# The other half's normalised rows turned by DMA instead of TensorE

### What does this kernel compute?

```python
xn = layernorm(x)
h = relu(xn @ gate_w1.T + gate_b1)
g = (h @ gate_w2.T + gate_b2).mean(axis=1)          # (batch, 8)
mW1 = W1 + einsum('be,efh->bfh', g, TW1)            # W2, b1 and b2 likewise
out = gelu(xn @ mW1.T + mb1) @ mW2.T + mb2
x + window_attention(xn) + out
```

### Which lines change?

For the 16 row tiles of the other half (n = 16 to 31) the eight TensorE transposes and the ScalarE copy are replaced by one transposing DMA transfer each (`dma_start_transpose`, 128 x 1024 bf16, 256 KB, SBUF to SBUF), issued by ScalarE after the relu of the first four output tiles of the block before. The gate's blocks 4 to 7 wait for their four transfers; a row buffer that held a tile of the other half is written again only when its transfer has landed. The last transposition (the 16 rows before the own half) stays on TensorE and is now number 16.

```diff
--- before.py
+++ after.py
@@ -163,6 +163,7 @@
     d_c2, d_id, v_one, a_gc = sem("d_c2"), sem("d_id"), sem("v_one"), sem("a_gc")
     d_x0 = [sem("d_x0_%d" % i) for i in range(2)]
     d_gw = [sem("d_gw%d" % i) for i in range(8)]
+    d_tr = [sem("d_tr%d" % i) for i in range(8)]
     d_w = [sem("d_w%d" % i) for i in range(3)]
     d_yd = [sem("d_yd%d" % i) for i in range(2)]
     d_xo = [sem("d_xo%d" % i) for i in range(2)]
@@ -196,6 +197,9 @@
         if j < 279:
             return 8 * (j // 9) + max(j % 9, 1)
         return 248 + 8 * ((j - 279) // 9) + max((j - 279) % 9, 1)
+
+    def turned(n):
+        return d_tr[n % 8], 16 * ((n - 16) // 8 + 1)
 
     def sync_prog(sync):
         for t in range(2):
@@ -273,7 +277,7 @@
         def transposes(n):
             if n >= 2:
                 tensor.wait_ge(a_tp, n - 1)
-            if n < 32:
+            if n < 16:
                 tensor.wait_ge(v_xn, n + 1)
                 for kt in range(8):
                     mm = tensor.transpose(tpb[n % 2][:, kt, :], xnr[:, n % 8, kt * 128:(kt + 1) * 128],
@@ -289,7 +293,11 @@
         for n in range(4):
             transposes(n)
         for b in range(8):
-            tensor.wait_ge(a_tp, 4 * b + 4)
+            if b < 4:
+                tensor.wait_ge(a_tp, 4 * b + 4)
+            else:
+                for n in range(4 * b, 4 * b + 4):
+                    tensor.wait_ge(*turned(n))
             if b == 7:
                 tensor.wait_ge(d_c2, 64)
             for ot in range(8):
@@ -304,10 +312,10 @@
                     mm = tensor.matmul(bank[n % 4], gw1[:, ot, kt, :], rhs,
                                        start=(kt == 0), stop=(kt == 7))
                 mm.then_inc(t_gm, 1)
-                if ot in SPOT[b > 0] and b < 7:
+                if ot in SPOT[b > 0] and b < 3:
                     transposes(4 * (b + 1) + SPOT[b > 0].index(ot))
                 if ot == 0 and b == 7:
-                    transposes(32)
+                    transposes(16)
 
         def unit(key):
             n = UN[key]
@@ -404,7 +412,7 @@
                 scores(i - 1, 1)
             if i == 0:
                 tensor.wait_ge(d_w[1], 16)
-                tensor.wait_ge(a_tp, 33)
+                tensor.wait_ge(a_tp, 17)
             if i < NCH:
                 proj(i, 0, "K", wk, q0, qn + WIN)
                 sumsq(i, 0)
@@ -554,8 +562,10 @@
             vector.wait_ge(a_rs, band + 1)
             for t in range(2):
                 n = 2 * band + t
-                if n >= 8:
+                if 8 <= n < 24:
                     vector.wait_ge(t_tp, n - 7)
+                elif n >= 24:
+                    vector.wait_ge(*turned(n - 8))
                 vector.tensor_scalar(xnr[:, n % 8, :], xb[:, t * D:(t + 1) * D],
                                      lnst[:, s0 + 24 + 2 * t:s0 + 25 + 2 * t],
                                      lnst[:, s0 + 30 + t:s0 + 31 + t],
@@ -708,15 +718,17 @@
             if n < 16:
                 scalar.activation(xnT3[:, :, WIN + n * 128:WIN + (n + 1) * 128], tpb[n % 2],
                                   AF.Copy).then_inc(a_tp, 1)
-            elif n < 32:
-                b = n // 4
-                if b >= 6:
-                    scalar.wait_ge(t_gm, 8 * (b - 1))
-                scalar.activation(xoh[:, b % 2, :, (n % 4) * 128:(n % 4 + 1) * 128], tpb[n % 2],
-                                  AF.Copy).then_inc(a_tp, 1)
             else:
                 scalar.activation(xnT3[:, :, 0:WIN], tpb[n % 2][:, :, 0:WIN],
                                   AF.Copy).then_inc(a_tp, 1)
+
+        def turn(n):
+            b = n // 4
+            scalar.wait_ge(v_xn, n + 1)
+            if b >= 6:
+                scalar.wait_ge(t_gm, 8 * (b - 1))
+            scalar.dma_start_transpose(out=xoh[:, b % 2, :, (n % 4) * 128:(n % 4 + 1) * 128],
+                                       in_=xnr[:, n % 8, :]).then_inc(d_tr[n % 8], 16)
 
         def gcast(ot):
             scalar.wait_ge(d_gw[ot], 16)
@@ -748,10 +760,12 @@
                     scalar.dma_start(out=cb[:, 0:1920], in_=ap["cb"][:, 0:1920]).then_inc(d_c2, 16)
                     scalar.dma_start(out=onesbf, in_=ap["cb"][:, 2048:2176]).then_inc(d_c2, 16)
                     scalar.dma_start(out=acc[0:WIN, 0:D], in_=ap["xh"]).then_inc(d_c2, 16)
-                if ot in SPOT[b > 0] and b < 7:
+                if ot in SPOT[b > 0] and b < 3:
                     put(4 * (b + 1) + SPOT[b > 0].index(ot))
+                if ot < 4 and 3 <= b < 7:
+                    turn(4 * (b + 1) + ot)
                 if ot == 0 and b == 7:
-                    put(32)
+                    put(16)
 
         last = NCH - 1
 
```

### What did one profiled run look like?

The page is one execution under the profiler, slowest core; times in us unless marked ns, Lnnn a source line. Parts: engine busy times, 40 slices in busy tenths (PEclk is TensorE's granted clock), DMA queues, the critical chain, the costliest instruction groups (busy, mean ns, idle before and its releaser), DMA issues.

```text
span 1177.0 us, 15147 instructions; the slowest of 8 cores (1154.5 to 1177.0 us)
## 1 busy us (share of the span) xinstructions
PE 920.8 (78%) x5362; PEld 508.0 (43%) x5362; DVE 781.0 (66%) x550; ACT 383.5 (33%) x995; POOL 15.3 (1%) x26
## 2 busy tenths in 40 slices
PE   3999998888888887999999986947566472657557
PEld 2455476667776663444444432413222130223222
DVE  3846079888888889666666633756474755746574
ACT  4766546666666665433333310000000000000000
POOL 0000000000000000000000000000000000000000
PEclk9999999888899998999999997978778686978779
DMA  9898749999999999999999999999999999999996
GB/s 279 278 221 216 254 144 291 325 326 315 328 314 319 315 327 312 327 331 324 336 335 340 325 334 316 303 321 326 301 341 324 323 317 324 291 333 326 305 289 226
DMA packets 54937, 358.42 MB, mean 305 GB/s; under 512 B 6512, under 2 KB 6672, under 8 KB 16592
## 3 DMA queue, kind: packets, MB, share of 16 engines
q1 hardware_dynamic: 46512, 324.03, 83.6%
q0 software_dynamic: 2992, 16.78, 6.5%
q10 hardware_dynamic: 5360, 16.65, 4.3%
HBM read 353.25 MB, written 12.58 MB: 311 GB/s over the span
## 4 chain that ended last, share of the span: by engine, by line
DMA 58%; DVE 21%; PE 12%; issue 7%; ACT 1%; DVEq 0%; SPq 0%; ACTq 0%
DMA ring_s<-ws 55%; DVE acc_s L532 14%; PE bank L304 9%; DVE Z_s L532 4%; DMA ring_s<-wl 2%; PE bank L435 1%; PE bank L279 1%; DVE nmax_s L607 1%; PE bank L503 1%; DVE lnst_s L546 1%; DMA ring_s<-x 1%; DVE Z_s L627 1%; ACT Z_s L799 0%; DVE Z_s L559 0%; ACT xnT_s L709 0%
## 5 line engine op out<-in xcount | busy, mean ns | idle before, releaser
L532 DVE SCALAR_TENSOR_TENSOR acc_s<-ring_s,gbc_s,acc_s 128x2048 f32<-128x2048 f32 (+1 forms) x194 | 443.3, 2285 | 186.8 <-DMA ring_s<-ws 177.2
L483 PE MATMUL bank<-Z_s 128*128 128x512 bf16 x992 | 237.7, 405 | 163.3 <-DVE Z_s L532 162.4
L483 PEld LDWEIGHTS bank<-Z_s 128*128 128x128 bf16 x992 | 101.2, 103 | 299.5 <-issue 197.8
L435 PE MATMUL bank<-xnT_s,Z_s 128*128 128x512 bf16 x1024 | 227.3, 385 | 2.4 <-ACT Z_s L856 2.4
L435 PEld LDWEIGHTS bank<-xnT_s,Z_s 128*128 128x128 bf16 x1024 | 101.2, 99 | 125.6 <-issue 9.0
L532 DVE SCALAR_TENSOR_TENSOR acc_s<-ring_s,gbc_s 128x2048 f32<-128x2048 f32 (+1 forms) x33 | 75.4, 2286 | 102.0 <-DMA ring_s<-ws 98.7
L856 ACT ACTIVATE Z_s<-bank,cf_s 128x512 bf16<-128x512 f32 x128 | 87.7, 687 | 129.4 <-PE bank L435 129.4
L326 PE MATMUL bank<-xnT_s,Z_s 128*128 128x208 bf16 (+3 forms) x1280 | 121.6, 254 | 0.8 <-ACT Z_s L778 0.7
L326 PEld LDWEIGHTS bank<-xnT_s,Z_s 128*128 128x128 bf16 x1280 | 116.0, 98 | 1.5 <-issue 1.2
L376 PE MATMUL bank<-Z_s,xnT_s 128*120 128x512 bf16 (+1 forms) x320 | 89.7, 438 | 11.3 <-ACT Z_s L778 11.3
L532 DVE SCALAR_TENSOR_TENSOR Z_s<-ring_s,gbc_s,acc_s 128x2048 bf16<-128x2048 f32 (+1 forms) x33 | 75.4, 2285 | 14.2 <-DMA ring_s<-ws 11.7
(11 more groups left out here) (69 smaller groups left out, 569.8 us busy)
## 6 DMA issues: line engine op xcount, KB each, us to landing
ring_s<-ws SPq DMA_DIRECT2D x275, 1024.0 KB, 10.3
ring_s<-x SPq DMA_DIRECT2D x15, 1024.0 KB, 16.3
ring_s<-wl SPq DMA_DIRECT2D x18, 512.0 KB, 6.1
Z_s<-gw SPq DMA_DIRECT2D x8, 512.0 KB, 15.5
Z_s<-ws SPq DMA_DIRECT2D x4, 1024.0 KB, 21.4
xnT_s<-yd POOLq DMA_DIRECT2D x1, 4096.0 KB, 22.8
yd<-Z_s POOLq DMA_DIRECT2D x9, 416.0 KB, 9.3
cb_s<-xoT ACTq DMA_DIRECT2D x7, 512.0 KB, 16.2
```

The lines of the kernel that those rows point to most:

```text
L435: mm = tensor.matmul(ps, m1v[g % SLOTS][:, kt, ft * 128:(ft + 1) * 128], xnT3[:, kt, WIN + tb * 512:WIN + (tb + 1) * 512], start=(kt == 0) ...
L483: mm = tensor.matmul(ps, m2v[k % 2][:, ft, :], u[:, 16 * half + ft, tb * 512:(tb + 1) * 512], start=(half == 0 and ft == 0), stop=(half == ...
L532: vector.scalar_tensor_tensor(dst, slot(k)[:, w], gbc[:, e:e + 1], slot(k - 1)[:, w] if e == 0 else acc[:, w], op0=ALU.mult, op1=ALU.add). ...
```

### How fast was the old version?

| | |
|---|---|
| median of 3 runs | 1175.79 us |
| the profiled execution's own time | 1178.89 us |
| its span (slowest core, core 7) | 1177.0 us |
| PE, DVE, ACT busy | 78%, 66%, 33% |
| DMA moved | 358.42 MB, mean 305 GB/s |
| chain that ended last | DMA 58% (`ring_s<-ws` 55%), DVE 21%, PE 12% |
| transposes L279, PE | 256 matmuls, 219 ns at the median |

### Did it help?

The kernel now needs 2.8% more time.

The changed kernel took 1221.23 us (median of 4 runs, 1201.84 to 1230.58), the kernel before beside it 1176.64 us. In some of these executions the cores of one die were granted a lower clock than the others; the comparison leaves those out, and gives 1.0279 times the time of before, 95% interval 1.0155 to 1.0403: some 33 us more. The profiled execution took 1201.84 us.

What follows compares the result with a forecast made beforehand. TensorE's matmuls bound the gate from 60 to 151 us, then the weight stream; the 7.2 us saved are used up and some 5 us of DMA time delay the weights, giving 1180 us, 8 times in 10 between 1166 and 1215.

Steps and rivals of the forecast that it cites:

- the sum: Whole kernel: the 7.2 us saved on TensorE are used up, some 5 us of DMA time delay the weights.
- Each group of transposes holds TensorE for 0.45 us, 7.2 us in all: TensorE in the gate, 60 to 151 us: removing 16 groups of eight transposes, 0.45 us each, saves 7.2 us.
- Turning the last band takes some 6 us more, and the gate ends near 150, as now: End of the gate: last band normalised at about 130 us, turning some 6, last block 14, so near 150.
- The engines' idle time takes most of the 24 us of DMA time: DMA engines up to the first refill: 19.4 us idle take most of the sixteen transfers' 24; some 5 delay weights.
- If a turned transfer holds all engines for 5 us, about 1236 us: Strongest way to a clear loss: sixteen transfers take 80 us, 60 beyond the idle time; slower by over 2%: 0.28.

### Why the prediction held the time but not the reason

**The main cause.** The rows of the other half now reach the gate's next block through a transfer that is issued about 7 us before the block starts (in the run with plain copies the fourth copy goes out at 82.56 us, and the matmuls before it end at 89.27) and lands some 20 us after its issue, because two 2 MB weight loads that GpSimd issues (wk and wv) are at the same DMA engines. TensorE, which had no gap in this stretch, then stands idle for 41 us in all (on the slowest core; waiting for landings, or for a ScalarE that is held in the issue of a transfer), and the gate's result comes at 191.17 us in place of 153.25. Three runs show it for plain copies. With plain copies in place of the turned transfers the kernel still took 1.0176 times the time of before and the gate's result came at 182.63 us; with the same copies and the two GpSimd loads put behind the gate's seventh block it took 0.9988 times, and the result came at 154.62 us. So 28.0 of the 29.4 us that plain copies lose go with the two loads. And with the same number of such copies added to the kernel before, where no block of the gate waits for them, it took 1.0006 times: there the traffic cost nothing at the end; the wait for its landing does. For the turned transfers themselves the same cause is argued, not shown: in the changed kernel (core 5) the two long holds of ScalarE begin 7.2 and 1.1 us behind the issue of the two loads and end at 96.78 and 133.39 us, close to the loads' landing (71.30 + 21.2 = 92.5 and 110.33 + 25.4 = 135.7 us).

**What was forecast.** 1180 us, between 1166 and 1215, and most likely within 2% of before. The comparison gives 1.0279 x 1176.64 = 1209 us: inside the range, but with a loss of 33 us where the sum had about 5, and beyond the 2%. That the range held is luck: it was wide enough for a loss that the sum did not contain.

**"Each group of transposes holds TensorE for 0.45 us, 7.2 us in all": right, and lost in the rest.** The 16 groups are gone: 64 matmuls of the gate in a row now take 13.97 us, where 64 with their four groups took 4 x 3.9 = 15.6 us.

**"Turning the last band takes some 6 us more, and the gate ends near 150, as now": this step failed.** It took one landing time for a transfer and added it once. The median landing was indeed 6.0 us, but a block needs the last of four, and beside the load of wv that one landed 25.95 us after its issue (111.43 us, core 5). The last band, forecast to be normalised at about 130 us, was so at 151.60, and from there to the landing of its last transfer (174.00 + 4.78 = 178.78 us) 27.2 us passed in place of 6. The trace of the kernel before could have warned: GpSimd's loads of wk and wv took 20.8 and 21.5 us to land and were issued at 70.8 and 100.3 us (core 5), just where the transfers for the first blocks of the other half go. The prediction charged DMA time as if it were spent anywhere in the stretch; a transfer with a reader 7 us away is charged by its latency.

**"The engines' idle time takes most of the 24 us of DMA time": right, but not what counted.** The sixteen turned transfers took 6.7% of 1200.0 us less the 4.3% of 1177.0 us that their queue had before, 80.4 - 50.6 = 29.8 us of the 16 engines, against the 24 assumed as twice the time of plain traffic. No row stood behind that factor; measured, it was 2.8 (29.8 us against 10.8 for plain copies). The DMA engines still stood idle from 180 to 200 us, with all prefetched weights landed, and as many plain copies of 256 KB, added to the kernel before with no block of the gate waiting for them, left its time at 1.0006. With plain copies of 8 KB in place of the turned transfers, nearly all of those bytes taken away, the kernel still took 1.0134 times the time of before.

**"If a turned transfer holds all engines for 5 us, about 1236 us": not what happened.** A turned transfer took 29.8 / 16 = 1.9 us of all engines. The loss came from waiting, in a form that the forecast didn't name.

**What the turned form adds.** The changed kernel's gate is 191.17 - 182.63 = 8.5 us later than that with plain copies. Its trace shows three issues that held ScalarE for 18.27, 21.96 and 11.92 us, where no plain copy's issue took over 1.02 us in any run; while held, ScalarE evacuates no PSUM bank and computes no statistics of rows, so the last band is normalised at 151.60 us in place of 114.49. The hold may for the most part be the same wait seen from the issuing side, since without it TensorE waits for the landing; no run shows that. Whether the 8.5 us are the hold, the greater DMA time or the packets was not told apart, and a turned transfer with the GpSimd loads out of its way was not tried.

**What the Trainium skill says of it.** The Trainium skill says, in "DMA: Bandwidth & Descriptors", section "Issuing engines are not separate DMA queues", that transfers of all issuing engines run on the same 16 DMA engines and interleave; this case agrees: copies on ScalarE's queue landed 21.13 and 20.24 us after issue beside GpSimd's loads, 8.05 and 6.82 us without them. The Trainium skill, same page, section "Queues, rings and completion order", has each DMA engine take turns among its queues packet by packet; that would fit that 8 KB copies, which have as many packets as those of 256 KB (57240 on the profile's page of either run), land as late, but no run here varied the packets alone.

### What carries over to other kernels?

When work moves from an engine to a DMA transfer, charge its landing time under the traffic of that stretch, and set it against the time from issue to first use; a transfer that nothing waits for can cost nothing (1.0006 here), and a plain copy of the same size with a reader 7 us behind it cost 1.8%. Before moving it, look at which other queues load at that time: here two loads that were needed only after the gate made the difference, and moving them took the whole loss of the plain copies away. Issue order on an engine that also drains PSUM matters too: an issue that doesn't return stops everything behind it on that engine.

### What did the runs show of the hardware?

- The issue of a turned transfer took 1.23 us on ScalarE's queue where it was not held, that of a plain copy of the same size 0.47 us; on all eight cores of the changed kernel single issues of turned transfers lasted 8 to 24 us while other queues were loading.
- A turned transfer of 256 KB made (22256 - 5360) / 16 = 1056 packets on its queue (5360 is the queue's count before), a plain copy (7664 - 5360) / 16 = 144. The sixteen plain copies took 5.1% of 1203.6 us less 50.6 us, 10.8 us of the 16 engines; the turned ones 29.8 us, 2.8 times as long. The Trainium skill, "Advanced Engine Details and Errata", section "X-Bar Transpose (TRN2)", has turned transfers as fast as plain ones; here they were not, and the measurement decides.
- Beside a 2 MB load on GpSimd's queue the copy that the gate waited for landed 18.2 to 22.6 us after its issue with 256 KB and 15.5 to 21.0 us with 8 KB; with the loads moved away, 6.7 to 10.0 us with 256 KB.
- After a pause TensorE came back at the lower of its two levels: from 130 to 140 us in the changed kernel (core 5), behind 19.48 us without work, the granted clock was 0.50 (1.2 GHz of 2.4), and matmuls of the gate took up to 634 ns against 379 at the median. The 16 matmuls behind the first pause took 5.90 us, where 16 took 3.62 before.
